# A causal attention core: exponentials over three banks, the mask added on TensorE, and a later place for GpSimd's additions

## What was changed

In the global core the 288 blocks of scores are taken in 96 triples, in six banks, and one exponential covers three banks (1,536 columns). The causal mask is no longer a multiplication on VectorE: for a block on the diagonal TensorE first writes the mask (0 or -30,000, bf16, times an identity) into the bank and adds the scores to it, as the local core does already. Values and output products share the two remaining banks. Sixteen products of full width that nothing uses run on TensorE ahead of the first scores. On GpSimd the additions of the kept input to X come after the low halves of the local layer instead of before them. The local core is the same work, written apart.

```diff
-K_MEAN, K_HEAD, K_ID, K_CAUS, K_BAND, K_MAGIC, K_N = 72, 200, 328, 456, 584, 712, 745
+K_MEAN, K_HEAD, K_ID, K_CAUS, K_BAND, K_MAGIC, K_LATE, K_N = 72, 200, 328, 456, 584, 712, 745, 873
+    c[:, K_LATE:K_LATE + 128] = np.where(p[None] > p[:, None], MASKED, 0.0)
-        two = [stack.enter_context(nc.psum_tensor(f"banks{i}", [128, 2, CH], f32)) for i in range(4)]
-        bank = [two[i // 2][:, i % 2, :] for i in range(8)]
+        banks = stack.enter_context(nc.psum_tensor("banks", [128, 8, CH], f32))
+        bank = [banks[:, i, :] for i in range(8)]
...
             pool_parts(pool, 0)
+            pool_parts(pool, 1)
             for c in range(NCH):
                 pool.wait_ge(x_kept, c + 1)
                 pool.wait_ge(normed, NCH * 3 + c + 1)
                 pool.tensor_tensor(X[:, tok(c)], X[:, tok(c)], x_in[:, tok(c)], ADD).then_inc(x_added, 1)
-            pool_parts(pool, 1)
...
+        def pe_global(pe):
+            U, TL, done_at = units(0), tiles(0), {}
+            for u, c in chunk_ends(0).items():
+                done_at[u + d_sum(0, c) - 1] = c
+            def scores(m):
+                if m == 0:
+                    pe.wait_ge(parts_ready, NIT)
+                if m == 1:
+                    pe.wait_ge(v_copied, 1)
+                if m >= 2:
+                    pe.wait_ge(exp_done, m - 1)
+                late = []
+                for s in range(3 * m, 3 * m + 3):
+                    o, kt = U[s // 4]
+                    if kt == TL[o][2] - 1:
+                        late.append(s)
+                        pe.matmul(bank[s % 6].rearrange("p (h q) -> p h q", h=4), late_b[:, :],
+                                  spread(ident_b[:, :], 1, 4), start=True, stop=False)
+                for s in range(3 * m, 3 * m + 3):
...
+                    ins = pe.matmul(bank[s % 6].rearrange("p (h q) -> p h q", h=4),
+                                    k_rows[0][r, b, 128 * kt:128 * kt + 128], q_rows[r, b, :, q0:q0 + 128],
+                                    start=s not in late, stop=True)
+                ins.then_inc(scores_ready, 1)
+            def values(u):
+                o, kt = U[u]
+                b, t, nk = TL[o]
+                pe.wait_ge(exp_done, triple_of(4 * u + 3) + 1)
+                if kt == 0 and o >= 2:
+                    pe.wait_ge(osb_ready, o - 1)
+                    if o - 2 in wo_after:
+                        pe.wait_ge(resid_ready, NCH * 2 + wo_after.index(o - 2) + 1)
+                for kv in range(KVH):
+                    ins = pe.matmul(bank[6 + o % 2][32 * kv:32 * kv + 32, :], vt[0][:, NQT * b + kt, kv, :],
+                                    ring(4 * u + kv, 1), start=(kt == 0), stop=(kt == nk - 1))
+                ins.then_inc(pv_done, 1)
...
+            pe.wait_ge(pads, PADS)
+            pe.wait_ge(rot_ready, NIT)
+            pe.wait_ge(gs_ready, NIT)
+            for k in range(16):
+                pe.matmul(bank[k % 4][:, :], band_b[:, :], spread(ident_b[:, :], 1, 4), start=True, stop=True)
+            scores(0)
+            scores(1)
+            u = 0
+            for m in range(1, NTR + 1):
+                if m + 1 < NTR:
+                    scores(m + 1)
+                while u < len(U) and triple_of(4 * u + 3) == m - 1:
+                    values(u)
+                    if u in done_at:
+                        outputs(done_at[u])
+                    u += 1
+            outputs(NCH - 1)
+        def act_global(act):
+            for m in range(NTR):
+                act.wait_ge(scores_ready, m + 1)
+                if m >= 4:
+                    act.wait_ge(pv_done, (3 * m - 10) // 4 + 1)
+                b = 3 * (m % 2)
+                act.activation(ring(3 * m, 3).rearrange("p (k c) -> p k c", k=3), banks[:, b:b + 3, :],
+                               ACT.Exp, scale=HD ** -0.5).then_inc(exp_done, 1)
...
-                if n == 0 and u < len(U) and u in E:
-                    for hp in range(2):
-                        dve.wait_ge(exp_done, 2 * u + hp + 1)
-                        v = probs[(2 * u + hp) % RING].rearrange("p (k h q) -> p k h q", k=2, h=4)
-                        dve.tensor_tensor(v, v, causal, MUL).then_inc(masked, 1)
```

More of the change, by code:

```diff
@@ L196, in build @@
         sb2_sum = sb("sb2_sum", [128, 1])
-        ident_b, band_b = (sb(n, [128, 128], bf16) for n in ("ident_b", "band_b"))
+        ident_b, band_b, late_b = (sb(n, [128, 128], bf16) for n in ("ident_b", "band_b", "late_b"))
         with nc.sbuf_tensor("arena", [128, AREA], f32) as arena:
@@ L1034, in build @@
         end_in = sem("end_in")
-        scores_ready, exp_done, masked, pv_done = (
-            sem(n) for n in ("scores_ready", "exp_done", "masked", "pv_done"))
+        scores_ready, exp_done, pv_done = (sem(n) for n in ("scores_ready", "exp_done", "pv_done"))
         osb_ready, on_ready, wo_ready = (sem(n) for n in ("osb_ready", "on_ready", "wo_ready"))
@@ L1047, in pool_attn @@
             pool.tensor_copy(band_b[:, :], const(K_BAND, 128)).then_inc(pads, 1)
-            pool.wait_ge(pads, 6)
+            pool.tensor_copy(late_b[:, :], const(K_LATE, 128)).then_inc(pads, 1)
+            pool.wait_ge(pads, 7)
             for b in range(B):
@@ L1058, in pool_attn @@
                 pool.tensor_tensor(X[:, tok(c)], X[:, tok(c)], x_in[:, tok(c)], ADD).then_inc(x_added, 1)
-            pool_parts(pool, 1)
-        PADS = 6 + B
+        PADS = 7 + B
         def pool_parts(pool, n):
@@ L1104, in fetch_q @@
                 if n == 1 and c == 0:
-                    sp.wait_ge(scores_ready, 2 * UG)
+                    sp.wait_ge(scores_ready, NTR)
                 for g in range(4):
@@ L1322, in build @@
         base_u, base_o = (0, UG), (0, len(tiles(0)))
+        NTR = 4 * UG // 3
         per_chunk = (NQT // 2, NLT)
@@ L1341, in chunk_ends, with d_sum, triple_of, out_bank @@
             return {u: o // per_chunk[n] for u, o in ends(n).items() if (o + 1) % per_chunk[n] == 0}
-        D_VALUES, D_COPY, D_NORM, D_OUT, D_SUM = 1, 2, 5, 9, 10
-        def pe_core(pe, n):
+        D_VALUES, D_COPY, D_NORM, D_SUM = 1, 2, 5, 10
+        def d_sum(n, c):
+            return 14 if (n, c) == (0, 1) else D_SUM
+        def triple_of(s):
+            return s // 3
+        def out_bank(c):
+            u = {c: u for u, c in chunk_ends(0).items()}[c] + d_sum(0, c) - 1
+            return (units(0)[u][0] if u < UG else len(tiles(0))) - 1
@@ new lines, in build, with ring, outputs @@
+        wo_after = [out_bank(c) for c in range(NCH)]
+        def ring(s, n):
+            at = CH * (s % 12)
+            return work[:, at:at + n * CH]
+        def pe_global(pe):
[17 more added lines that the diff above has]
+                for s in range(3 * m, 3 * m + 3):
+                    kv, (o, kt) = s % 4, U[s // 4]
+                    b, t, _ = TL[o]
+                    if kv == 0 and kt == 0 and o % per_chunk[0] == 0:
+                        if t == 0:
+                            pe.wait_ge(k_in[b], 64)
+                        pe.wait_ge(q_in[o // per_chunk[0]], 64)
+                    r, q0 = slice(32 * kv, 32 * kv + 32), 128 * t
+                    ins = pe.matmul(bank[s % 6].rearrange("p (h q) -> p h q", h=4),
[14 more added lines that the diff above has]
+                ins.then_inc(pv_done, 1)
+            def outputs(c):
+                pe.wait_ge(osb_ready, wo_after[c] + 1)
+                out_product(pe, 0, c, wts["g_o"], 6 + wo_after[c] % 2)
+            pe.wait_ge(pads, PADS)
[15 more added lines that the diff above has]
+            outputs(NCH - 1)
@@ L1346, in pe_core, with pe_local @@
+        def act_global(act):
[6 more added lines that the diff above has]
+                               ACT.Exp, scale=HD ** -0.5).then_inc(exp_done, 1)
+        def pe_local(pe):
+            n = 1
             U, TL, done_at = units(n), tiles(n), chunk_ends(n)
-            wo = wts["g_o" if n == 0 else "l_o"]
+            wo = wts["l_o"]
@@ L1357, in scores @@
                 if u == 0:
-                    if n == 1 and hp == 0:
+                    if hp == 0:
                         for k in range(16):
@@ L1362, in scores @@
                 else:
-                    pe.wait_ge(exp_done, 2 * (base_u[n] + u) + hp - 1)
+                    pe.wait_ge(exp_done, NTR + 2 * u + hp - 1)
                 q0 = o // per_chunk[n] % 2 * CH + at
-                k0 = 128 * kt if n == 0 else q0
                 for kv in (2 * hp, 2 * hp + 1):
-                    if n == 1:
-                        pe.matmul(bank[kv][:, 0:4 * w].rearrange("p (h q) -> p h q", h=4), band_b[0:w, :],
-                                  spread(ident_b[0:w, 0:w], 1, 4), start=True, stop=False)
+                    pe.matmul(bank[kv][:, 0:4 * w].rearrange("p (h q) -> p h q", h=4), band_b[0:w, :],
+                              spread(ident_b[0:w, 0:w], 1, 4), start=True, stop=False)
                 for kv in (2 * hp, 2 * hp + 1):
                     r = slice(32 * kv, 32 * kv + 32)
```

(40 more changed lines are left out.)

## What the kernel has to compute

```python
q, k, v = ...                       # 16 heads of 8; 4 key/value heads, each for 4 query heads
scores = einsum('bhqd,bhkd->bhqk', q, k) / sqrt(8)
scores = where(causal, scores, -1e30)
probs  = softmax(scores)
x1 = x + merge_heads(einsum('bhqk,bhkd->bhqd', probs, v)) @ g_wo   # global
# then rmsnorm, the local layer: the same with a window of 32 keys,
# its own projections and its own residual
```

## Where the time went without the edit

| | us |
|---|---|
| median of 3 runs | 769.77 (767.78 to 772.67) |
| the profiled execution | 770.84 |
| its span | 769.0 |
| busy in the span: TensorE | 614.7 (80%) |
| VectorE | 492.9 (64%) |
| ScalarE | 407.6 (53%) |
| GpSimd | 119.8 (16%) |
| first exponential of the global core starts | 350.8 |
| last PSUM copy of the global core starts | 501.57 |

### One profiled run, no edit

How to read it: one execution, slowest core, us unless ns; L and a number is a source line. 1 busy time by engine, 2 the same in 40 slices (tenths; PEclk the granted TensorE clock), 3 DMA queues, 4 the chain that set the end, 5 groups by cost and what they waited for, 6 DMA issues and landing times.

```text
span 769.0 us, 11971 instructions
## 1 busy us (share of the span) xinstructions
PE 614.7 (80%) x4592; PEld 336.6 (44%) x4592; DVE 492.9 (64%) x959; ACT 407.6 (53%) x562; POOL 119.8 (16%) x131
## 2 busy tenths in 40 slices
PE   3978996799999997767999899948599965068890
PEld 1437774445888873231222222213233325057770
DVE  8999999874887786685341752456714657006765
ACT  4720111554777777357999999942466524013330
POOL 0100000840000004020000000011200000733654
PEclk9997998989999998786999999977699976579995
DMA  5008003000000006036300000000462100262521
GB/s 192 0 3 163 12 4 121 5 0 1 1 0 1 1 2 268 0 113 209 118 1 1 29 29 1 20 8 14 156 204 92 36 21 5 71 226 67 176 96 34
DMA packets 33406, 48.06 MB, mean 62 GB/s; under 512 B 13885, under 2 KB 20029, under 8 KB 32541
## 3 DMA queue, kind: packets, MB, share of 16 engines
q1 hardware_dynamic: 29332, 36.19, 14.8%
q0 software_dynamic: 3632, 10.90, 4.1%
q10 hardware_dynamic: 384, 0.20, 0.1%
HBM read 34.74 MB, written 10.34 MB: 59 GB/s over the span
## 4 chain that ended last, share of the span: by engine, by line
PE 51%; DVE 25%; issue 7%; ACT 7%; DMA 4%; POOL 3%; SPq 2%; ACTq 0%; POOLq 0%; DVEq 0%
PE banks L1391 7%; PE banks L1372 6%; ACT work L1423 4%; PE banks L1558 4%; PE banks L239 4%; PE banks L240 4%; PE banks L241 4%; DVE work L311 3%; PE banks L1568 3%; PE banks L1368 2%; DVE work L310 2%; PE banks L809 2%; POOL x_sorted L1647 2%; PE banks L840 2%; PE banks L798 2%
## 5 line engine op out<-in xcount | busy, mean ns | idle before, releaser
L1423 ACT ACTIVATE work<-banks 128x1024 f32<-128x1024 f32 (+2 forms) x192 | 173.5, 952 | 36.1 <-PE banks L1372 34.8
L1372 PE MATMUL banks<-half 32*128 32x512 f32 (+2 forms) x384 | 89.5, 490 | 14.6 <-POOL half L1069 6.7
L1391 PE MATMUL banks<-work,arena 128*32 128x512 f32 (+2 forms) x768 | 97.2, 579 | 2.6 <-DVE work L1463 2.1
L1372 PEld LDWEIGHTS banks<-half 32*128 32x128 f32 x384 | 35.6, 186 | 110.9 <-ACT work L1423 83.5
L1463 DVE TENSOR_TENSOR work<-work,cst 128x1024 f32<-128x1024 f32 x32 | 38.2, 1223 | 55.5 <-ACT work L1423 55.5
L926 ACT ACTIVATE arena<-banks,w_m_b 128x512 f32<-128x512 f32 x64 | 44.1, 690 | 29.6 <-PE banks L241 29.6
L989 DVE TENSOR_TENSOR arena<-arena,banks 128x512 f32<-128x512 f32 x64 | 43.9, 688 | 18.9 <-ACT arena L926 18.5
L1434 DVE COPY arena<-banks 128x512 f32<-128x512 f32 (+2 forms) x40 | 23.4, 584 | 48.8 <-PE banks L1391 48.8
L239 PE MATMUL banks<-half 128*128 128x512 f32 x128 | 52.2, 408 | 1.2 <-DVE half L902 1.2
L240 PE MATMUL banks<-half 128*128 128x512 f32 x128 | 49.9, 390 | 0.0
L241 PE MATMUL banks<-half 128*128 128x512 f32 x128 | 49.9, 389 | 0.0
(11 more groups left out here) (273 smaller groups left out, 1191.7 us busy)
## 6 DMA issues: line engine op xcount, KB each, us to landing
half<-q_parts SPq DMA_DIRECT2D x32, 256.0 KB, 3.9
q_parts<-half SPq DMA_DIRECT2D x16, 256.0 KB, 3.9
arena<-in_rope SPq DMA_DIRECT2D x2, 1536.0 KB, 8.4
arena<-arena SPq DMA_DIRECT2D x48, 64.0 KB, 2.1
half<-k_parts SPq DMA_DIRECT2D x16, 128.0 KB, 2.9
x_sorted<-in_empty SPq DMA_DIRECT2D x1, 1950.0 KB, 14.3
arena<-x_sorted SPq DMA_DIRECT2D x15, 130.0 KB, 3.9
w_m_w<-in_m_w SPq DMA_DIRECT2D x1, 1280.0 KB, 5.5
```

Source lines behind the costliest of these rows:

```text
L1372: ins = pe.matmul(bank[kv][:, 0:4 * w].rearrange("p (h q) -> p h q", h=4), k_rows[n][r, b, k0:k0 + 128], q_rows[r, b, :, q0:q0 + w], start ...
L1391: ins = pe.matmul(bank[4 + o % 2][32 * kv:32 * kv + 32, 0:4 * w], vt[n][:, tile, kv, :], p[:, kv % 2 * CH:kv % 2 * CH + 4 * w], start=(kt ...
L1423: act.activation(p, two[hp][:, :, 0:4 * w], ACT.Exp, scale=HD ** -0.5).then_inc(exp_done, 1)
```

## A guess before measuring

The prediction took ScalarE's exponentials to bound the global core's middle, with TensorE nearly as full. Savings of 12, 2.4 and 2 us, less 2 us for shared banks, were summed to about 14.5 us: 755 us, range 747 to 765.

## On the chip

Faster: a run takes 1.6% less time than it did.

The changed kernel takes 758.57 us (median of 4 runs, 757.71 to 760.62) against 771.22 us before; the ratio is 0.9843, 95% interval 0.9817 to 0.987. It is faster by about 12 us.

A forecast was written before the change was run, and what follows sets the result against it.

The forecast's parts named there:

- the exponentials: Global core: 96 wider exponentials take about 130 us instead of 147, 5 us kept for gaps, about 12 us saved.
- the end of the core: End of the global core: two VectorE multiplications leave the chain, saving 2.4 us.
- GpSimd's additions: Second norm: additions to X stretch three steps from 0.70 to 1.33 us; moving them back gives about 2 us.
- shared banks: Global core: outputs and values newly sharing banks may cost 2 us.
- the late start: Start of the global core: the burst runs while TensorE waits 6.67 us and ends perhaps 0.4 us late.
- Scores run side by side: Global core, TensorE: four scores in four row groups took 0.80 us where two took 0.79 us, so they overlap.
- The danger that was named: Global core: without score overlap at full clock, TensorE is full for 149 us, kernel about 769 us; no separate chance given.
- Wider exponentials: Global core, ScalarE: 0.83 ns a column and 0.17 us fixed give 1.35 us between starts, from 0.92 us.
- the comparison of TensorE with ScalarE over three units: Global core: three units with four score groups need about 5.3 us of TensorE, four exponentials 5.4 us.

## Looking back

### Why the prediction was right, and what was off

The prediction was 755 us, from a sum of about 14.5 us; 758.57 us were measured, 12.65 us less than before. Its direction and its mechanism hold; terms were off in size. The terms as given, 12 us for the exponentials, 2.4 us for the end of the core and 2 us for GpSimd's additions, less 2 us for shared banks, make 14.4 us; the 0.4 us of the late start is not in it.

**The main cause.** The core's stretch, from its first exponential to its last copy, is 10.0 us shorter because of the triples, and the masks on TensorE take part of that back. With no mask at all triples took 132.3 us and pairs 148.2 us, 15.9 us less, of which about 2 us are the burst (the sixteen unused products). TensorE's masks then cost triples 8.5 us (140.8 us), where VectorE's multiplication had cost pairs 2.6 us (150.8 us): 15.9 - 8.5 + 2.6 = 10.0.

Why triples gain can be read from one step. With pairs TensorE needs 0.43 us for scores and 0.50 us for half a product with values, so 0.93 us, where ScalarE needs 0.92 us from one exponential's start to the next (four in 3.78 us, less the last one's 1.02, over three). Both are full, and 64 masks in pairs cost nearly all that they take, 15.9 us (148.2 to 164.1 us). With triples TensorE needs 0.44 us for scores and 0.74 us for three quarters of a product, so 1.18 us against ScalarE's 1.33 us; over 96 steps that is an estimated 14 us of room, and the masks, which take 17 us, cost 8.5 us.

Neither part alone was faster. Moved alone, with pairs kept, the mask made the kernel slower, 784.84 us against 771.35; triples with the mask left on VectorE took 776.06 us. But there the values of a diagonal unit stand right behind its exponential and wait for VectorE. That triples need the mask on TensorE is therefore shown for this order only; with the values one step later it was not tried.

**Scores run side by side: right.** The prediction took from two rows at half clock that four groups of scores cost TensorE no more than two. At full clock three hold it for 0.44 us, two for 0.43 us. The danger that was named, that they don't overlap at full clock and the kernel stays at 769 us, did not come about. The Trainium skill ("TensorE: Matmul & The Clock Gate", in "Why this matters for your kernels") says that matmuls of few rows in distinct row groups run concurrently, and the trace agrees.

**Wider exponentials: right, and the size of one.** The prediction made 1.35 us from start to start out of two shorter forms; without a mask it is 1.33 us (eleven in 14.91 us, less the last one's 1.60, over ten). In the changed kernel itself a run of fifteen goes at 1.38 us. The Trainium skill ("ScalarE: Activation LUTs", in "What ACT_TABLE_LOAD costs") gives 186 ns and 0.833 ns a column with immediate operands and an overlap of about 93 ns, so an estimated 1.372 us; the trace's 1.33 us is 3% less.

**The term that was mis-sized: the core's exponentials and their gaps.** The prediction set 130 us for the exponentials and 5 us for gaps, so 12 us saved. Measured from the first exponential to the end of the last are 133.0 us busy and 6.5 us of gaps, 139.5 in place of 135 us; with the end, 10.0 us came of the 14.4 that were set. The step that was off is the comparison of TensorE with ScalarE over three units. It gave TensorE 5.3 us against 5.4 us and so a little room. With what was measured, a diagonal unit's four masks at 1.07 us and not 4 x 0.23, it is 2.97 us for values, 1.76 for scores and 0.71 for masks, so 5.44 us, against 4 x 1.33 = 5.32 us: with the masks TensorE is the fuller one. It was also a comparison of means. Masks come three in one step, and the output product of a chunk falls in between: of the 6.5 us of gaps 3.1 us are three waits of 1.03 us behind output products, which without masks were 0.41 us each, and nine waits of 0.29 to 0.73 us stand at steps with masks. An exponential that comes late without a visible wait costs too: busy time is 133.0 us with the masks and 129.9 us without.

**The end of the core: right in size, in part by luck.** Taking VectorE's multiplication out of the kernel before shortened the stretch by 2.6 us, where 2.4 us were set. But only 1.35 us of it lie at the end (from the last exponential's end to the last copy 2.54 us before, 1.19 us without a mask), since one of the two multiplications ran beside the last exponential; the rest lies earlier in the core. In the changed kernel three masks of TensorE stand ahead of the last exponential, 0.82 us on the chain, which the sum had only as a mean.

**GpSimd's additions: right.** About 2 us were set and 1.9 us measured, by the change and by putting them back alone. VectorE's step with both inputs in SBUF takes 1.32 us beside a GpSimd addition and 0.70 us without; the step that reads PSUM keeps its 0.68 us. The Trainium skill ("Advanced Engine Details and Errata", in "GPSIMD Details") says that GpSimd shares a read and a write interface with VectorE and conflicts with its instructions of two SBUF inputs; the trace agrees. In their new place, 543.36 to 548.29 us, VectorE waits for the local core anyway.

**The burst and the banks.** The sixteen unused products were set to end 0.4 us late, and the first exponential is 0.9 us late against the kernel before: the next matmul behind them comes 0.45 us late, and three masks of 0.74 us in all stand ahead of the first scores. At half clock these masks would have made it later still: without the burst the first exponential came another 0.46 us later and the stretch was 1.9 us longer, 2.4 us by the traces. The 2 us set aside for outputs and values sharing two banks were not found: without masks all of ScalarE's gaps in triples come to 2.7 us.

**What is not the change.** 2.0 us of the 13.1 us between the two profiled executions lie between the local core's last output products and the last norm's first subtraction, and come from TensorE's clock there (below).

### What to carry to other kernels

When two engines take turns and both are nearly full, give the work that is moved a price from the room per step, not from the share of busy time: the same 64 products cost 15.9 us in steps with no room and 8.5 us in steps with 0.15 us. Then ask where they bunch: here three in one step, and an output product beside them. Measure both arrangements without the disputed work as well: here that showed the wide step to be the gain, and the moved mask to be a price. Where small matmuls run side by side, as the scores do here (three for 0.44 us, two for 0.43 us), a wider step is nearly free.

### What the runs showed of the hardware that was not expected

TensorE's clock fell inside a dense core. With the mask on VectorE TensorE waited 1.72 us once at 429.6 us and was busy for 2.60 us of the 4 us before 431 us; the granted clock fell to 0.50 (0.67 as the mean of the next 4 us, 0.50 in the 4 us behind them), the lower of the two levels of 1.2 and 2.4 GHz, and a product with values took 1.94 us in place of 1.06.

In the last norm the clock came out either way, whatever was changed ahead of it. The product that ends the local core's output, by the timeline of the changed kernel and of the one with the additions first:

```profile
614.48 0.70 PE L1173 MATMUL banks<-arena,w_l_o 128*128 128x254 f32 x2 [2.28 <-DVE arena L1538]
```

```profile
618.22 1.22 PE L1173 MATMUL banks<-arena,w_l_o 128*128 128x254 f32 x2 [2.28 <-DVE arena L1538]
```

It took 0.70 us in the changed kernel and in the two kernels that were slower than before (pairs with the mask on TensorE, triples with it on VectorE), and 1.22 us before, without the burst, with the additions first and without masks. The eight products of the norm behind it took 3.60 us in the changed kernel alone and 5.1 us or more in all the others; these two make the 2.0 us. What decides it was not tried; such a 2 us can't be booked to a change.
